# Per-head rows of an attention kernel: own weights and reciprocals spread through DRAM, four of the reads issued by ScalarE

**Profiler page.** How to read it: one execution, slowest core, us unless ns; L and a number is a source line. 1 busy time by engine, 2 the same in 40 slices (tenths; PEclk the granted TensorE clock), 3 DMA queues, 4 the chain that set the end, 5 groups by cost and what they waited for, 6 DMA issues and landing times.

```text
span 2024.1 us, 29434 instructions
## 1 busy us (share of the span) xinstructions
PE 1760.7 (87%) x9024; PEld 1335.4 (66%) x9024; DVE 839.9 (41%) x1338; ACT 705.0 (35%) x1255; POOL 651.8 (32%) x518
## 2 busy tenths in 40 slices
PE   6989879888788878788799546999999999999998
PEld 5656556556556556466566224888888888888886
DVE  4554454454544554454454623432323232323222
ACT  3344333334333433343344323432323232323231
POOL 2356356464563654645553422010101010101010
PEclk8989889989899889889799668999999999999999
DMA  6443443443534434444433343332313131413121
GB/s 136 75 82 71 86 85 78 78 86 75 94 81 77 87 70 91 80 82 75 85 75 74 95 88 104 107 61 68 74 51 78 47 78 47 83 44 81 46 42 21
DMA packets 379888, 153.69 MB, mean 76 GB/s; under 512 B 287571, under 2 KB 339795, under 8 KB 379811
## 3 DMA queue, kind: packets, MB, share of 16 engines
q1 hardware_dynamic: 374966, 152.05, 36.4%
q10 hardware_dynamic: 4844, 0.78, 0.2%
HBM read 60.97 MB, written 24.15 MB: 42 GB/s over the span
## 4 chain that ended last, share of the span: by engine, by line
PE 72%; SPq 18%; DMA 5%; issue 3%; DVE 2%; ACT 1%; DVEq 0%; POOL 0%; ACTq 0%
PE ps_proj L1354 14%; PE ps_max L1306 6%; PE ps_max L1308 6%; PE ps_max L1307 6%; SPq L390 5%; PE ps_score L1422 5%; PE ps_num L1435 5%; SPq L409 5%; PE ps_max L1395 4%; SPq L373 4%; PE ps_num L1306 3%; PE ps_num L1308 3%; PE ps_num L1307 3%; PE ps_score L1306 3%; PE ps_score L1308 3%; PE ps_score L1307 3%
## 5 line engine op out<-in xcount | busy, mean ns | idle before, releaser
L1016 DVE TENSOR_REDUCE m_col<-ps_max 128x1 f32<-128x512 f32 x512 | 335.5, 686 | 398.7 <-PE ps_max L1395 396.5
L794 ACT ACTIVATE p_f<-ps_score 128x512 f32<-128x512 f32 x512 | 302.6, 598 | 443.2 <-PE ps_score L1422 389.2
L670 POOL TENSOR_TENSOR p_sum<-p_sum,p_f 128x512 f32<-128x512 f32 x256 | 326.1, 1305 | 0.2 <-ACT p_f L794 0.2
L1395 PE MATMUL ps_max<-stacks 97*128 97x512 f32 x512 | 197.8, 438 | 86.9 <-DMA stacks<-parts 80.8
L1354 PE MATMUL ps_proj<-in_hi,w_hi 128*128 128x512 f32 x512 | 223.1, 436 | 48.3 <-DVE parts L998 36.0
L1209 DVE TENSOR_TENSOR h_lo<-h_f,h_hi 128x512 fp32r<-128x512 f32 x128 | 88.0, 688 | 414.2 <-ACT h_hi L898 414.0
L1422 PE MATMUL ps_score<-stacks 99*128 99x512 f32 x512 | 229.6, 450 | 29.5 <-ACT p_f L794 28.0
L712 POOL TENSOR_TENSOR z_f<-z_f,a_raw 128x512 f32<-128x512 f32 x28 | 35.8, 1290 | 676.9 <-ACT z_f L907 654.4
L1354 PE MATMUL ps_proj<-in_lo,w_hi 128*128 128x512 f32 x512 | 221.3, 432 | 0.0
L1354 PE MATMUL ps_proj<-in_hi,w_lo 128*128 128x512 f32 x512 | 217.7, 425 | 0.0
L667 POOL TENSOR_TENSOR p_sum<-p_f 128x512 f32<-128x512 f32 x128 | 168.0, 1334 | 71.3 <-PE ps_max L1449 71.3
(11 more groups left out here) (141 smaller groups left out, 2987.5 us busy)
## 6 DMA issues: line engine op xcount, KB each, us to landing
stacks<-parts SPq DMA_DIRECT2D x384, 128.0 KB, 2.4
raw<-in_x_dram SPq DMA_DIRECT2D x128, 64.0 KB, 2.1
raw<-in_fside_BxSxS_dram SPq DMA_DIRECT2D x128, 64.0 KB, 2.2
spread<-own_s SPq DMA_DIRECT2D x128, 64.0 KB
spread<-den SPq DMA_DIRECT2D x128, 64.0 KB
attn_scratch<-num SPq DMA_DIRECT2D x32, 256.0 KB, 7.2
x_raw<-in_x_dram SPq DMA_DIRECT2D x128, 64.0 KB, 2.1
we_raw<-in_L_cond_We_dram SPq DMA_DIRECT2D x32, 256.0 KB, 2.9
```

Of the source, the lines that this page charges most:

```text
L670: pool.tensor_tensor(p_sum[:, j], p_sum[:, j], p_f[:, i], ALU.add).then_inc(sum_made, 1)
L794: act.activation(p_f[:, i], ps_score[i % 2][:, :], ACT.Exp, scale=SCALE).then_inc(p_made, 1)
L1016: dve.tensor_reduce(m_col[:, n % C, n // C:n // C + 1], ps_max[n % 3][:, :], AX.X, ALU.max).then_inc(max_made, 1)
L1395: pe.matmul(ps_max[n % 3][:, :], q_st[0:KM, r, j, P * t:P * (t + 1)], k_st[0:KM, r, j, :], start=True, stop=True).then_inc(max_mm, 1)
```

**Starting point.**

| what | value |
|---|---|
| median of 3 runs | 2032.14 us (2031.56 to 2033.59) |
| the profiled execution, its own time | 2025.96 us |
| its span in the trace | 2024.1 us |
| TensorE matmul busy | 1760.7 us (87%) |
| VectorE busy | 839.9 us (41%) |
| ScalarE busy | 705.0 us (35%) |
| GpSimd busy | 651.8 us (32%) |
| chain that ended last: TensorE | 72% |
| chain that ended last: SyncE's queue | 18% |
| chain that ended last: DMA | 5% |
| mean granted TensorE clock | 0.925 of full speed |

**Computes.**

```python
B, S, D, H, DH = 8, 512, 512, 16, 32
query = seq2 + b_self                                   # seq2 = fside_BxSxS_0
key   = concatenate([x + b_prev, seq2 + b_self], 1)
value = concatenate([x, seq2], 1)
q, k, v = (query @ Wq + bq), (key @ Wk + bk), (value @ Wv + bv)     # split into 16 heads of 32
score_prev = einsum('bhqd,bhkd->bhqk', q, k[:, :, :512]) * SCALE    # masked beyond the row's length
score_self = (q * k[:, :, 512:]).sum(-1, keepdims=True) * SCALE     # one own score per head and query
weights = softmax(concatenate([score_prev, score_self], -1))
attn = weights[..., :-1] @ v[:, :, :512] + weights[..., -1:] * v[:, :, 512:]
x = x + attn @ Wo + bo
h = gelu(x @ W1 + b1)
x = x + concatenate([h @ W2 + b2, h @ We[expert] + be[expert]], -1)
```

**Modification.** The own weights and the reciprocals now go by DRAM: `own_s` and `den` (128 x 128) are stored whole, and four DMAs read each head's four rows from there, repeated over 32 partitions. For that the matmuls that make them write all 32 rows of a block (`sum_heads`, `ones` and `m_col` get 32 columns in place of 8). SyncE keeps the reads of the own weights. ScalarE issues both stores in slot 15, and the reads of the reciprocals in slot 3 of the group after. The copy of the maxima's columns moves from ScalarE to VectorE. The buffer `m_hi` goes; `m_neg` takes its place.

```diff
--- before.py
+++ after.py
@@ -39,6 +39,8 @@
 
     attn_dram = nc.dram_tensor("attn_scratch", (B, C, P, S), F32, kind="Internal").ap()
     resid_dram = nc.dram_tensor("resid_scratch", (B, C, P, S), F32, kind="Internal").ap()
+    own_dram = nc.dram_tensor("own_scratch", (2, C, DH, P), F32, kind="Internal").ap()
+    den_dram = nc.dram_tensor("den_scratch", (C, DH, P), F32, kind="Internal").ap()
     mask_dram = nc.dram_tensor("mask_scratch", (B, 2, S), F32, kind="Internal").ap()
 
     keep = ExitStack()
@@ -111,12 +113,11 @@
         q_f = sb1("q_f", [P, S])
         qk_f = sb1("qk_f", [P, S])
         own_s0 = sb1("own_s0", [P, P])
-        m_hi = sb1("m_hi", [P, P], F32R)
         m_neg = sb1("m_neg", [P, P], F32R)
         less_hi = sb1("less_hi", [P, 1])
-        m_col = sb1("m_col", [P, C, 2 * HG])
+        m_col = sb1("m_col", [P, C, DH])
         sum_heads = sb1("sum_heads", [P, DH])
-        ones = sb1("ones", [P, DH])
+        ones = sb1("ones", [P, DH + HG - 1])
         bias = sb1("bias", [P, 3, C])
         b_in = sb1("b_in", [P, C, 2])
         b_qk = sb1("b_qk", [P, 2, C])
@@ -197,9 +198,10 @@
         turn_mm = sem("turn_mm")
         m_s_made, m_hi_made, m_lo_made = sem("m_s_made"), sem("m_hi_made"), sem("m_lo_made")
         m_landed = [sem(f"m_landed{r}") for r in range(2)]
-        m_twice = sem("m_twice")
+        m_rows = sem("m_rows")
         own_less_made, ow_made = sem("own_less_made"), sem("ow_made")
-        ow_landed = sem("ow_landed")
+        ow_stored, ow_landed = sem("ow_stored"), sem("ow_landed")
+        den_stored = sem("den_stored")
         over_den_landed = sem("over_den_landed")
         score_mm = sem("score_mm")
         p_made = sem("p_made")
@@ -397,23 +399,26 @@
                     sp.dma_start(f(q_st[KM:KM + 2, r, :, P * t:P * (t + 1)]),
                                  f(m_neg[DH * t:DH * t + 2 * HG, :])).then_inc(m_landed[r], DMA)
 
-            def rows_of(tile, t):
-
-                return bass.AP(tile[:, :].tensor, DH * t * P, [[P, HG], [0, DH], [1, P]])
-
             def own_weights(b, c):
 
                 G = C * b + c
-                sp.wait_ge(ow_made, G + 1)
-                for t in range(C):
-                    sp.dma_start(own_rows[:, P * t:P * (t + 1)], rows_of(own_s[c % 2], t)).then_inc(ow_landed, DMA)
-
-            def over_den(b, c):
-
-                G = C * b + c
-                sp.wait_ge(rden_made, G + 1)
-                for t in range(C):
-                    sp.dma_start(over_den_rows[:, P * t:P * (t + 1)], rows_of(den, t)).then_inc(over_den_landed, DMA)
+                sp.wait_ge(ow_stored, DMA * (G + 1))
+                for j in range(HG):
+                    sp.dma_start(own_rows[DH * j:DH * (j + 1), :].rearrange("k (t q) -> k t q", t=C),
+                                 own_dram[c % 2, :, j].partition_broadcast(DH)).then_inc(ow_landed, DMA)
+
+            def store_over_den():
+
+                sp.wait_ge(rden_made, C * B)
+                sp.wait_ge(over_den_landed, HG * DMA * (C * B - 1))
+                sp.dma_start(den_dram.rearrange("t k q -> (t k) q"), den[:, :]).then_inc(den_stored, DMA)
+
+            def last_over_den():
+
+                sp.wait_ge(den_stored, DMA * C * B)
+                for j in range(HG):
+                    sp.dma_start(over_den_rows[DH * j:DH * (j + 1), :].rearrange("k (t q) -> k t q", t=C),
+                                 den_dram[:, j].partition_broadcast(DH)).then_inc(over_den_landed, DMA)
 
             def store(b, c):
                 wait(sp, attn_made, C * b + c + 1)
@@ -504,8 +509,6 @@
                         residual(0, 1)
                         residual(0, 2)
                         residual(0, 3)
-                    if not (first and g == 0):
-                        over_den(*after(b, g, -1))
                     if more:
                         stack_pair(*after(b, g, 2), 1)
                     if last and g == 2:
@@ -580,8 +583,9 @@
             expert_bias(0)
             w2_piece(2)
             expert_weights(0, 1)
-            over_den(B - 1, C - 1)
+            store_over_den()
             w2_piece(3)
+            last_over_den()
             store(B - 1, C - 2)
             store(B - 1, C - 1)
             expert_weights(0, 2)
@@ -683,7 +687,7 @@
             pool.wait_ge(mask_landed, 2 * DMA)
             pool.memset(ones[:, :], 0.0).then_inc(den_ones_made, 1)
             pool.wait_ge(den_ones_made, 1)
-            pool.memset(ones[:, C - 1:C], 1.0).then_inc(den_ones_made, 1)
+            pool.memset(ones[:, HG - 1:DH + HG - 1:HG], 1.0).then_inc(den_ones_made, 1)
 
 
             def batch(b, first, last):
@@ -759,16 +763,10 @@
                 wait(act, av_mm, C * C * b)
                 act.copy(v_st[:, t], ps_proj[1 - t % 2][:, :]).then_inc(v_made, 1)
 
-            def maxima_twice(b, c):
-
-                G = C * b + c
-                act.wait_ge(max_made, TILES * (G + 1))
-                act.copy(m_col[:, :, HG:2 * HG], m_col[:, :, 0:HG]).then_inc(m_twice, 1)
-
             def own_row(b, c):
                 G = C * b + c
                 act.wait_ge(own_mm, G + 1)
-                wait(act, ow_landed, HG * DMA * (G - 1))
+                wait(act, ow_stored, DMA * (G - 1))
                 wait(act, den_made, G - 1)
                 act.copy(own_s[c % 2][:, :], ps_own).then_inc(own_made, 1)
 
@@ -785,6 +783,23 @@
                 act.wait_ge(own_less_made, G + 1)
                 wait(act, ov_made, G)
                 act.activation(own_s[c % 2][:, :], own_s[c % 2][:, :], ACT.Exp, scale=SCALE).then_inc(ow_made, 1)
+                wait(act, ow_landed, HG * DMA * (G - 1))
+                act.wait_ge(ow_made, G + 1)
+                act.dma_start(own_dram[c % 2].rearrange("t k q -> (t k) q"), own_s[c % 2][:, :]).then_inc(ow_stored, DMA)
+
+            def store_over_den(b, c):
+
+                G = C * b + c
+                act.wait_ge(rden_made, G + 1)
+                wait(act, over_den_landed, HG * DMA * G)
+                act.dma_start(den_dram.rearrange("t k q -> (t k) q"), den[:, :]).then_inc(den_stored, DMA)
+
+            def over_den(b, c):
+
+                act.wait_ge(den_stored, DMA * (C * b + c + 1))
+                for j in range(HG):
+                    act.dma_start(over_den_rows[DH * j:DH * (j + 1), :].rearrange("k (t q) -> k t q", t=C),
+                                 den_dram[:, j].partition_broadcast(DH)).then_inc(over_den_landed, DMA)
 
             def probabilities(b, g, i):
                 G, (t, j) = C * b + g, tile_at(i)
@@ -823,7 +838,6 @@
             k_out(0, 1)
             q_out(0, 1)
             v2_out(0, 1)
-            maxima_twice(0, 0)
             own_row(0, 0)
             v_out(0, 0)
             v_out(0, 1)
@@ -838,13 +852,16 @@
                     maximum = not (last and g == C - 1)
                     for i in range(TILES):
                         if i == 12 and maximum:
-                            maxima_twice(*nxt)
                             own_row(*nxt)
                         if i == 15 and maximum:
                             own_weight(*nxt)
                         probabilities(b, g, i)
                         if i == 13 and maximum:
                             maxima(*nxt, range(2, C))
+                        if i == 3 and not (first and g < 2):
+                            over_den(*after(b, g, -2))
+                        if i == 15 and not (first and g == 0):
+                            store_over_den(*after(b, g, -1))
                         if i == 0 and maximum and not (first and g == 0):
                             v2_out(*nxt)
                         if g == 0 and not first and i in v_out_at:
@@ -913,6 +930,7 @@
                                   end_z_t[QUAD * q:QUAD * (q + 1), c].rearrange("p (tb f) -> p tb f", f=QUAD)
                                   ).then_inc(stored[c % 2], DMA)
 
+            over_den(B - 1, C - 2)
             for c in range(C - 1):
                 y_high(0, c, first_x[c])
             act.activation(warm[:, :], bv_col[:, :], ACT.Gelu).then_inc(warm_made, 1)
@@ -964,7 +982,7 @@
             dve.wait_ge(zeros_made, 1)
             for j in range(HG):
                 rows = slice(DH * j, DH * (j + 1))
-                dve.memset(sum_heads[rows, j:2 * HG:HG], 1.0).then_inc(zeros_made, 1)
+                dve.memset(sum_heads[rows, j:DH:HG], 1.0).then_inc(zeros_made, 1)
             dve.wait_ge(consts_made, 3)
             dve.tensor_reduce(less_hi[:, :], ident_f[:, :].rearrange("p (t k) -> p t k", k=DH)[:, :, HG:2 * HG],
                               AX.XY, ALU.add, negate=True).then_inc(zeros_made, 1)
@@ -1016,6 +1034,13 @@
                 dve.tensor_reduce(m_col[:, n % C, n // C:n // C + 1], ps_max[n % 3][:, :], AX.X,
                                   ALU.max).then_inc(max_made, 1)
 
+            def maxima_rows(b, c):
+
+                G = C * b + c
+                dve.wait_ge(max_made, TILES * (G + 1))
```

(20 more changed lines are left out.)

**Predicted.** TensorE sets the pace in attention but stops 160.5 us for transfers late in SyncE's queue. 54 + 30 - 12 = 72 us of gain gives 1960 us, range 1900 to 2015.

**After the run.** The edit saved 13.8% of the run time.

| what | before | after |
|---|---|---|
| median | 2032.87 us (2031.56 to 2035.87, 4 runs) | 1752.49 us (1749.96 to 1753.88, 4 runs) |
| span of the profiled execution | 2024.1 us | 1750.0 us |
| TensorE matmul busy | 1760.7 us | 1688.4 us |
| span less matmul busy | 263.4 us | 61.6 us |
| mean granted TensorE clock | 0.925 | 0.985 |

The ratio is 0.8618 (95% interval 0.8603 to 0.8632): 280 us faster. The two spans differ by 274.1 us, and two parts make that up: TensorE stands 201.8 us less, and its 9024 matmuls take 72.3 us less.

The account below looks back on a forecast made before the run.

Parts of the forecast that it names:

- these three kinds: TensorE's attention-stage stops: 80.8 us for stacks of the maxima, 43.7 for turned maxima, 36.0 for `k_lo`; together 160.5 us.
- ScalarE stood 5.30 us: In one group ScalarE waited 5.30 us for the second pair's stack copies; TensorE supposedly stood for want of its exponentials.
- The change takes the 5.84 us out of SyncE's queue: One group's four reads of the reciprocals leave SyncE's queue ahead of the second pair, about as long as the 5.30 us stop.
- Two thirds of 80.8 us: Share of TensorE's attention-stage stops for the stacks of the maxima expected to go: 54 us.
- a good third of 79.7 us: Share of TensorE's stops for turned maxima and `k_lo` expected to go, as loads come some 6 us earlier: 30 us.
- ScalarE's price, 12 us: Charge for ScalarE issuing four reads in slot 3, mostly hidden by slack: 0.4 us in each of 30 groups.
- The copy of the maxima on VectorE "hardly counts": Moving this copy to VectorE saves a hop of some tenths of a us.
- The way to a slower kernel: Four ScalarE issues take 5.84 us before the key's output in all 30 groups, stacks stay late: about 2100 us; slower, chance 0.12.
- The sum: Attention-stage gains of 54 and 30 us less ScalarE's 12 us: 72 us faster, so 1960 us.

**Why the prediction missed, though its sign and its bottleneck were right.**

The main cause of the 280 us: before, each group made eight DMAs that read four SBUF rows, every row 32 times. Such reads were slow (61 ns per packet of 512 bytes, under a fifth of the DMA engines busy), and all that was queued behind them waited. The change reads the same rows from DRAM at 28 to 30 ns per packet. With four of the eight put back from SBUF on ScalarE the kernel took 1973.7 us against 1752.5; with all eight read from DRAM in the old form, 1769.7 us; with SBUF as the source but 32 rows read 4 times each, over more engines, 1763.8 us. So neither SBUF as the source nor the old form was slow by itself; four repeated rows read from SBUF in that form were.

- **What bounds the kernel: right.** The prediction named TensorE as the pace, held up for 160.5 us by transfers that SyncE's queue issued late. From 100 to 900 us the waits of these three kinds fell from 133.9 to 4.4 us, and SyncE's queue fell from 18% to 1% of the chain that ended last. One reading beside it was wrong: that TensorE stood for want of exponentials while ScalarE stood 5.30 us. In all of 100 to 1150 us before, TensorE waited little for them, and in the group that the prediction read its stop of 2.56 us was for the stacks themselves:

```profile
PE ps_score L1422 <- ACT p_f L794: 3.0, 4, 1.2
```

- **"The change takes the 5.84 us out of SyncE's queue": the step that failed.** It counted the reads of the reciprocals as 5.84 us of issuing that goes elsewhere, and gave the reads from DRAM no speed of their own. Moved alone, with the reads still from SBUF, they gained nothing: 2037.3 us against 2030.9. They then held ScalarE for 6.8 to 10.6 us in each group looked at, and TensorE waited 97.3 us for exponentials. What pays is that the reads are short. The six stack copies, the own weights' reads and the store that follow went from 7.93 + 5.72 + 2.13 = 15.78 us to 3.95 + 1.95 + 0.38 = 6.28 us in one group: 9.5 us saved on top of the 5.84 that were counted. The sign was in the trace of before: six copies of one form took 3.92 us ahead of the slow reads and six more 7.93 us right behind them.
- **Two thirds of 80.8 us and a good third of 79.7 us, 84 us in all: too small.** These were the hoped-for shares of the stops for stacks and of the other two kinds. Nearly all of the three kinds went, and TensorE stood 201.8 us less. With some 15 us freed in SyncE's queue in place of 5.84, hardly anything in the stage was late any more. And 47 us of it (68.5 less 21.2) lie in the 200 us around the end of attention, which the stops counted up to 1150 us mostly left out. Before, ScalarE waited 20.1 us there for weights of the next stage, which SyncE's queue issues too.
- **The clock: left out, 72.3 us.** The prediction took no account that the matmuls themselves would be shorter: a score matmul took 450 ns in the mean before and 419 after. The clock is the likely cause, which no run tests by itself. The stretches of before around one stop show it at work; the columns are length, busy time of TensorE, weight loads, VectorE, ScalarE and GpSimd, then granted clock, DMA share and GB/s:

```profile
533.50:536.00 2.50, 0.86 (x3) 0.67 (x4) 0.23 (x1) 0.00 (x0) 0.00 (x0) 0.88 0.90 202
...
537.00:539.00 2.00, 2.00 (x7) 1.25 (x6) 1.05 (x3) 1.72 (x4) 0.00 (x0) 0.55 0.19 27
539.00:541.00 2.00, 2.00 (x10) 1.65 (x9) 1.70 (x3) 2.00 (x5) 1.96 (x2) 1.00 0.19 26
```

TensorE stood for most of the first stretch. In the next shown it runs at a granted clock of 0.55, near the 1.2 GHz level, and does 7 matmuls in 2 us; only then come 1.00 (2.4 GHz) and 10 matmuls. Over longer stretches, before and then after:

```profile
300.00:500.00 200.00, 172.45 (x1010) 122.02 (x999) 97.75 (x164) 75.83 (x146) 108.98 (x86) 0.91 0.42 81
500.00:700.00 200.00, 157.91 (x941) 111.69 (x940) 99.23 (x164) 73.87 (x143) 105.37 (x82) 0.90 0.44 83
```

```profile
300.00:500.00 200.00, 196.99 (x1288) 139.43 (x1290) 136.09 (x228) 99.87 (x187) 144.70 (x113) 1.00 0.50 109
500.00:700.00 200.00, 197.21 (x1243) 140.86 (x1236) 129.87 (x216) 96.89 (x181) 142.23 (x111) 1.00 0.53 113
```

- **ScalarE's price, 12 us: too large.** Four issues on ScalarE were estimated at 2.8 us and took 1.82 us, and TensorE had no wait for exponentials between 100 and 900 us, so nothing of the charge was seen.
- **The copy of the maxima on VectorE "hardly counts": right.** With the copy back on ScalarE the changed kernel took 1753.5 us, so the 43.7 us of waits that bore its name before came from what was late before it.
- **The way to a slower kernel was a real mechanism for another kernel.** It supposed that an issue on ScalarE lasts as long as on SyncE, 5.84 us for four, and gave 2100 us. That happened where the reads were moved but stayed in SBUF, yet the time was 2037 us; SyncE's queue was relieved at the same time, its six stack copies taking 3.88 us.

The sum was 72 us where 280 were measured, and 1752.5 us lies 147.5 us under the lower bound of 1900.

The Trainium skill has a rule on the share of engines, in "DMA: Bandwidth & Descriptors", section "Rules for kernel authors": the slowest dimension of the access patterns sets how many of the 16 DMA engines a transfer uses, and one of size 4 leaves at most 4. The shares of 0.195 (from SBUF) and 0.235 (from DRAM) with the four-row form agree with that bound of 0.25; in the changed kernel, where the outermost dimension is 32, the share is 0.398. The Trainium skill says in "DMA: Bandwidth & Descriptors", section "Issuing engines are not separate DMA queues", that starting DMAs from several engines saves only the issuing time. The 2037 us of the move alone agree.

**What to carry to other kernels.**

When DMA issues of one form take twice as long in one place of the queue as in another, look at the transfer just ahead and at the DMA engines' busy share there: a low share with a full queue means that one transfer runs on few engines. Work out the time of a packet too, since the share alone misleads: 0.195 at 61 ns cost most of the 280 us, 0.235 at 27 ns only 17. Make that transfer short before handing it to another engine, since a slow one holds whoever issues it. And where TensorE stops often for a few us, count the stops and also what its lower clock after each of them costs.

**What was not expected of the hardware.**

Packets of 512 bytes took 61 to 64 ns when read from four SBUF rows repeated 32 times, and 27 ns when read from DRAM in the same form. SBUF as a source of 32 or 128 rows gave 29 to 34 and 24 to 27 ns and let the issues run at 0.60 us. Small copies of eight different SBUF rows on few engines took 28 ns or less per packet, so few engines reading SBUF are not slow as such; it points to the 32 repeats of one row. It stays open whether 32 repeats would be slow over many engines too: only 4 repeats were tried there. Also, a DMA issue took longer with slow reads in the queue: 0.44 us in the median for a read of 64 KB after the change, 1.28 us before, and on ScalarE 6.71 us for four, in which its arithmetic stood.
